# Decoder layer: constant products at the start, turned rows and low parts in another order, query low part moved within the pass

### What does this kernel compute?

```python
h = layernorm(x)
g, v, d = h @ Wg.T + bg, h @ Wv.T + bv, h @ Wd.T + bd
x = x + scan(0.001 + 0.998 * sigmoid(d), sigmoid(g) * tanh(v))
h = layernorm(x)
q, k, v = h @ Wq.T, ctx @ Wk.T, ctx @ Wv.T
dot = where(mask == 0, -inf, q @ k.T / sqrt(512))
x = x + softmax(dot) @ v
h = layernorm(x)
gate, up = silu(bitlinear(h, w_gate)), bitlinear(h, w_up)
out = x + bitlinear(gate * up, w_down)   # weights to -1, 0, 1 by their mean size; activations to 8 bits
```

### What does the change do?

TensorE first does 16 products of the identity with itself into a bank that nothing reads. The second product of Wq and Wk comes before the first two turned pieces, the third before the next two. ScalarE and VectorE make the parts of Wq and Wk for the later products before the parts of the first turned rows; VectorE does the first pair before it waits for the LayerNorm. In the recurrent stage pieces 4 and 5 are turned after step 1 and pieces 6 and 7 within step 2; ScalarE's high parts of them follow (pieces 6 and 7 at the beginning of its step 2). In the pass VectorE's query low part goes from the middle to the end. Functions and their work are otherwise as before.

```diff
@@ -646,14 +646,17 @@
                 pe.wait_ge(wabs_v, 2)
                 pe.matmul(wall[m], ones[:, :], wsum[:, m, :], start=True, stop=True).then_inc(wall_ready, 1)
 
+
+            for _ in range(16):
+                pe.matmul(psT[:, 0:P], ident[:, :], ident[:, :], start=True, stop=True)
             m_product(0)
+            m_product(1)
             turn_rows(0)
             turn_rows(1)
-            m_product(1)
+            m_product(2)
             for n in (2, 3):
                 pe.wait_ge(hT_ready, n - 1)
                 turn_rows(n)
-            m_product(2)
             m_product(3)
             pe.wait_ge(hT_ready, HB)
             for j in range(2 * KD - 1):
@@ -663,13 +666,13 @@
                     pe.wait_ge(tanh_ready, 3 * (j - 2) + 3)
                     weight_total(TOTAL_AT[j])
                 sru(j, 0, 1)
-                if j == 1:
-                    for n in (4, 5):
+                if j == 2:
+                    for n in (6, 7):
                         pe.wait_ge(hT_ready, n - 1)
                         turn_rows(n)
                 sru(j, 1, 3)
                 if j == 1:
-                    for n in (6, 7):
+                    for n in (4, 5):
                         pe.wait_ge(hT_ready, n - 1)
                         turn_rows(n)
                 elif j == 0:
@@ -956,9 +959,9 @@
 
             qk_parts_hi(1)
             qk_parts_hi(2)
+            qk_parts_hi(3)
             rows_hi(0)
             rows_hi(1)
-            qk_parts_hi(3)
             rows_hi(2)
             rows_hi(3)
             weights_hi(0, 0, 2)
@@ -968,10 +971,13 @@
             m_hi(3)
             weights_hi(1)
             for j in range(2 * KD - 1):
+                if j == 2:
+                    rows_hi(HB + 2)
+                    rows_hi(HB + 3)
                 sru_tanh(j)
-                if j < 2:
-                    rows_hi(HB + 2 * j)
-                    rows_hi(HB + 2 * j + 1)
+                if j == 1:
+                    rows_hi(HB)
+                    rows_hi(HB + 1)
                 if j + 2 < KD:
                     weights_hi(j + 2)
                 if j == 2 * KD - 2:
@@ -1242,16 +1248,16 @@
             dve.wait_ge(x_in[0], 32)
             for b in range(HB):
                 ln_stats(b, b)
+            qk_parts_lo(1)
             dve.wait_ge(rstd_ready, 1)
             normalise(0)
             normalise(1)
-            qk_parts_lo(1)
             qk_parts_lo(2)
+            qk_parts_lo(3)
             rows_lo(0)
             normalise(2)
             rows_lo(1)
             normalise(3)
-            qk_parts_lo(3)
             rows_lo(2)
             rows_lo(3)
             weights_lo(0, 0, 2)
@@ -1501,14 +1507,14 @@
                 copy_q3(f)
                 result(f - 1)
                 softmax_max(b + 1, 0)
-                if b < B - 2:
-                    q_lo(b + 2)
                 softmax_inv(b)
                 hidden_all(f)
                 quant_hidden(f, f % 2)
                 y_lo(b, 0)
                 softmax_max(b + 1, 1)
                 y_lo(b, 1)
+                if b < B - 2:
+                    q_lo(b + 2)
 
 
             dve.wait_ge(mask_in, 16)
```

### What does the profiler show before the change?

How to read it: one execution, slowest core, us unless ns; L and a number is a source line. 1 busy time by engine, 2 the same in 40 slices (tenths; PEclk the granted TensorE clock), 3 DMA queues, 4 the chain that set the end, 5 groups by cost and what they waited for, 6 DMA issues and landing times.

```text
span 303.4 us, 4086 instructions
## 1 busy us (share of the span) xinstructions
PE 277.2 (91%) x1464; PEld 205.8 (68%) x1464; DVE 227.8 (75%) x477; ACT 145.9 (48%) x231; POOL 100.9 (33%) x74
## 2 busy tenths in 40 slices
PE   0999999999998999898989899899989999987974
PEld 0589999999996875455567477577558668654552
DVE  1779788998885895226798986996996895829980
ACT  1456597722864323243439247446634826224530
POOL 2105570002001000041345942960971773700800
PEclk9999999999999999999999999999999999999999
DMA  7999990086089945466430417408317200010002
GB/s 211 387 312 392 364 382 9 1 300 255 0 275 321 342 172 176 125 210 180 181 113 0 130 42 247 134 2 274 106 43 232 83 15 0 1 31 0 1 1 63
DMA packets 23140, 46.38 MB, mean 153 GB/s; under 512 B 1307, under 2 KB 9499, under 8 KB 22095
## 3 DMA queue, kind: packets, MB, share of 16 engines
q1 hardware_dynamic: 23118, 46.11, 45.8%
HBM read 44.47 MB, written 1.64 MB: 152 GB/s over the span
## 4 chain that ended last, share of the span: by engine, by line
PE 73%; DVE 14%; issue 4%; ACT 4%; DMA 2%; POOL 0%; SPq 0%; DVEq 0%; ACTq 0%
PE bank L565 10%; PE bank L567 10%; PE bank L566 9%; PE bank L804 8%; PE bank L826 6%; PE bank L753 5%; PE psS L721 5%; PE psS L565 4%; PE psS L566 4%; PE psS L567 4%; DMA w_k<-in_Wk 2%; PE bank L575 2%; DVE hid L1423 2%; PE bank L816 1%; PE psS L584 1%
## 5 line engine op out<-in xcount | busy, mean ns | idle before, releaser
L511 POOL TENSOR_TENSOR ctxT_lo<-ctxT_raw,ctxT_hi 128x1448 fp32r<-128x1448 f32 (+1 forms) x10 | 32.8, 3283 | 57.7 <-ACT ctxT_hi L994 57.7
L518 POOL TENSOR_TENSOR ctx_lo<-ctx_raw,ctx_hi 128x1536 fp32r<-128x1536 f32 (+2 forms) x15 | 36.3, 2449 | 12.0 <-ACT ctx_hi L1001 12.0
L1050 ACT ACTIVATE tt<-bank,col 112x512 f32<-112x512 f32 (+1 forms) x26 | 17.9, 687 | 27.4 <-PE bank L804 26.2
L804 PE MATMUL bank<-w_gate,h3T 128*112 128x512 bf16 (+1 forms) x104 | 26.9, 381 | 3.6 <-DVE hid L1423 2.9
L826 PE MATMUL bank<-w_down,hidT 128*112 128x512 bf16 (+1 forms) x112 | 25.6, 380 | 1.4 <-ACT hidT L1067 1.4
L804 PE MATMUL bank<-w_up,h3T 128*112 128x512 bf16 (+1 forms) x104 | 26.7, 379 | 0.0
L565 PE MATMUL bank<-hT_hi,w_lo 128*128 128x400 f32 x64 | 22.6, 353 | 0.0
L567 PE MATMUL bank<-hT_hi,w_hi 128*128 128x400 f32 x64 | 22.1, 345 | 0.0
L566 PE MATMUL bank<-hT_lo,w_hi 128*128 128x400 f32 x64 | 22.1, 345 | 0.0
L804 PEld LDWEIGHTS bank<-w_gate,h3T 128*112 128x112 bf16 (+1 forms) x104 | 12.3, 124 | 14.1 <-DVE hid L1423 4.3
L826 PEld LDWEIGHTS bank<-w_down,hidT 128*112 128x112 bf16 (+1 forms) x112 | 13.4, 125 | 10.9 <-ACT hidT L1067 1.9
(11 more groups left out here) (203 smaller groups left out, 747.9 us busy)
## 6 DMA issues: line engine op xcount, KB each, us to landing
ctx_raw<-in_ctx_rows SPq DMA_DIRECT2D x7, 1280.0 KB
ctxT_raw<-in_ctx_cols SPq DMA_DIRECT2D x7, 724.0 KB, 4.6
ctxT_raw<-in_ctx_cols SPq DMA_DIRECT2D x7, 720.0 KB, 9.2
raw<-in_w_gateT SPq DMA_DIRECT2D x1, 4096.0 KB, 21.6
raw<-in_w_downT SPq DMA_DIRECT2D x1, 4096.0 KB, 14.9
w_down<-in_w_upT SPq DMA_DIRECT2D x2, 1024.0 KB, 22.7
raw_rest<-in_w_upT SPq DMA_DIRECT2D x2, 1024.0 KB, 22.0
x<-in_x SPq DMA_DIRECT2D x2, 672.0 KB, 10.1
```

What stands on the lines that cost most here:

```text
L511: pool.tensor_tensor(ctxT_lo[:, :, t0:t1], ctxT_raw[:, :, t0:t1], as_f32(ctxT_hi[:, :, t0:t1]), ALU.subtract).then_inc(ctxT_ready[hf], 1)
L518: pool.tensor_tensor(ctx_lo[par][0:r, j0:j1, :], ctx_raw[par][0:r, j0:j1, :], as_f32(ctx_hi[0:r, j0:j1, :]), ALU.subtract).then_inc(ctx_re ...
L804: mm = pe.matmul(gu_bank(f, c)[i][0:n, :], h3T[:, k, 0:n], w[:, k, c * 512:(c + 1) * 512], start=(k == 0), stop=(k == KD - 1))
L1050: act.activation(tt[c % 2][0:n, :], gu_bank(f, c)[0][0:n, :], ACT.Tanh, scale=sg[par][0:n, :]).then_inc(t_ready, 1)
```

### What were the times without the change?

| | before |
|---|---|
| median of 3 runs | 305.35 us |
| profiled execution | 305.39 us |
| its span | 303.4 us |
| TensorE busy | 277.2 us (91%) |
| VectorE busy | 227.8 us (75%) |
| ScalarE busy | 145.9 us (48%) |
| GpSimd busy | 100.9 us (33%) |

### Faster or slower?

Run time went up by 0.61%.

The changed kernel took 306.84 us, the median of 21 runs (305.48 to 308.58), against 304.98 us for the kernel before, run beside it (21 runs, 304.06 to 306.56). The ratio is 1.0061 with a 95% interval from 1.0042 to 1.0081: slower by some 0.6%. The profiled executions took 307.04 us with a span of 305.0 us, against 305.39 and 303.4 us (before). The mean granted clock of TensorE lies between 0.983 and 0.989 in all 21 executions of the changed kernel; in the profiled execution of the kernel before it is 0.999.

A forecast was written before the change was run, and what follows sets the result against it. TensorE, busy 91% of the span, was taken to set the time. From 305.35 us, 2.1 us were added for the start and recurrent stage together and 2.6 us taken off for the passes: about 304.9 us, range 303.0 to 307.0.

The forecast's parts named there:

- The start: TensorE's first products: constant products absorb the slow stretch, recurrent stage begins near 22.6 instead of 23.77 us, gain 1.2 us.
- The delay of the weight total: Recurrent stage: VectorE's sums come late, TensorE stalls 3.6 us; the start's gain is lost and 2.1 us more.
- The stage bound by TensorE: Whole kernel: TensorE sets the time, busy 91% of the span; the change touches three places where it waits or runs slowly.
- the slow pace behind the wait: After the 3.6 us stall: TensorE falls back to the slow pace for some 4 us, giving about 307 us.
- The passes: Three passes: moving VectorE's query low part to the end returns 2.6 us, with 0.3 us for a later LayerNorm.

### Why was the prediction wrong?

The forecast was 304.9 us, slightly faster than the kernel before. The kernel became slower, 306.84 against 304.98 us. The measured time lies inside the range that was given (303.0 to 307.0), but on the other side.

**The main cause.** The new order of the turned pieces 4 to 7 (here: rows 4 to 7) in the recurrent stage makes VectorE late: it gets through its sums of the weight sizes, and with them to the weight total, 26.83 us after the stage's start instead of 23.11. With the old order put back in the changed kernel, the rest of the change left in, that distance was 22.99 us and the kernel took 300.49 us (the kernel before, run beside it, took 305.23). With the new order alone put into the kernel before, it took 313.25 us. The old order thus makes the changed kernel 6.35 us faster. In the profiled executions that is 3.8 us of delay, 1.5 us of slow clock behind it, and 1.0 us by which the stage happened to begin earlier in the one than in the other.

**The start: right.** It was said that the constant products take the slow pace upon themselves, that the first product needs 3.4 us instead of 5.9, and that the stage begins near 22.6 instead of 23.77 us. It began at 22.63, and the first product took 3.6 us. That the start was hit to 0.03 us is partly luck: in the profiles of five other kernels with these constant products, all with the same start, the stage began between 21.39 and 22.32 us.

**The delay of the weight total: right in mechanism, a little small.** It was said that ScalarE's high parts of rows 6 and 7 stand behind its two sums, that VectorE's sums follow, that TensorE waits 3.6 us, and that the total moves 2.1 us later. TensorE waited 3.35 us, and VectorE's first addition moved from 46.88 to 49.46, 2.6 us later. VectorE's sums ended at 48.89 us, where 48.9 had been counted; but this end was set against 46.88 us, the addition of the kernel before, and the addition comes some 0.5 us behind the sums in both. With rows 4 and 5 back in time and only rows 6 and 7 behind the sums, the distance to the total was 26.92 us: that place is enough for the whole delay. But the late rows 4 and 5 cost 2.7 us alone, with rows 6 and 7 moved ahead of the sums; the prediction passed this over.

**The stage bound by TensorE: wrong, without changing the sum.** The prediction opened with TensorE as what sets the time. When the weight total was moved into step 3, so that TensorE had 4.4 us of useful products to make in place of the wait, it did not wait there and kept its clock, and the kernel still took 306.27 us: from the total to the last scan it was 38.5 us, with or without that lead. (The move itself made the total 0.8 us later.) The wait was a sign of VectorE's delay, and it cost time only by the slow clock behind it.

**The step that failed: the slow pace behind the wait was left out of the sum.** A fall to the slow pace was named as the strongest way to slower, with about 307 us, and the sum priced it at nothing. In the trace of the changed kernel the granted clock is 0.65 from 49.5 to 54 us, right behind TensorE's wait, and the way from the weight total to the last scan grows by 1.55 us. With the wait filled by 16 useless products the clock stayed at 1.00 there, and those 1.5 us were gone; that kernel took 304.73 us.

**The passes: right, sized too small.** It was said that the move of the query low part brings 2.6 us over three passes, with 0.3 us for a later LayerNorm already taken off. The three passes became 3.5 us shorter. At the pass's end VectorE made that part in 0.57 instead of 2.21 us, and still waited 1.4 to 1.7 us for TensorE afterwards.

**The last stage: not foreseen, and as large.** Behind the three passes, from the fourth tile's LayerNorm to the last result, the profiled execution lost 1.66 us more, at a granted clock of 0.59 between 280.6 and 284.6 us, behind the same pauses as in the kernel before. Of the six profiled kernels with the moved query part five have this stretch, of the two without it none. It need not come: two of the four executions with the old order of rows, the query part still moved, had a mean granted clock of 1.000. No run moved that part alone, so whether the shorter passes bring it is open.

The sum of the profiled executions is thus -1.14 + 3.72 + 1.55 - 3.51 + 1.66 = +2.28 us up to the last result, where -0.5 was forecast; the medians give 306.84 - 304.98 = +1.86. Of the 2.8 us between forecast and trace the slow pace behind the wait is 1.55 us, the last stage 1.66 us and the delay of the total 0.5 us; the passes gave back 0.9 us more than forecast.

### What carries over to other kernels?

Before work is moved on one engine, follow what stands behind it in the lists of the engines that wait for it: here rows that TensorE needed only later held up VectorE, whose list took 38.5 us from the weight total to the last scan. A wait of a busy engine is not yet the loss; a run that fills it with useful work tells whether that engine or the one that it waits for is the limit. And a wait of TensorE of 2.4 to 3.8 us must be priced with the slow stretch that can follow it: here some 1.5 us in three traces and 2.8 us in a fourth.

### What did the runs show of the hardware?

TensorE's granted clock fell after a wait of 3.35 us, and did not when the same wait was filled with products that nobody reads. It fell after a wait of 2.37 us too, in the kernel with rows 6 and 7 ahead of ScalarE's sums. The Trainium skill, TensorE: Matmul & The Clock Gate, Part 1, says that "the default state is throttled, and activity releases the throttle". The trace agrees: the clock fell to a mean of 0.65 after the wait of 3.35 us, and under the products that followed it was back at 1.00 from 54 to 60 us.

The constant products, the same 16 in each of six profiled kernels, took 6.61, 6.28, 6.07, 5.81, 5.24 and 5.20 us, so the start gains 1 us more or less from one execution to the next. In the two shortest a stretch of 1 us shows 7 of their instructions at first and 11 from 5.4 us on; in the longest it shows 6 or 7 up to 8.4 us. The granted clock reads 1.00 there in each, so only the pace shows the change. The same section of the Trainium skill says that the moment of the change varies from run to run, by half a microsecond. The pace in these traces agrees that it varies, but by more: from 5.4 us to beyond 8.4.

VectorE's scan took 0.99 us in the kernel before, and 1.84 us in the changed one at 40.64 us, where GpSimd was making weight low parts; at 51.13 us, where GpSimd had nothing to do, it took 0.99 us there too. Timeline of GpSimd, changed kernel:

```profile
30.65 5.67 POOL L504 TENSOR_TENSOR w_lo<-w_raw,w_hi 128x512 fp32r<-128x512 f32 x3 [0.20 <-ACT w_hi L937]
38.14 5.43 POOL L504 TENSOR_TENSOR w_lo<-w_raw,w_hi 128x512 fp32r<-128x512 f32 x3 [1.82 <-ACT w_hi L937]
```

In the kernel before these groups took 4.16 and 4.35 us. The query low part, 2.21 us beside GpSimd's low parts in the middle of the pass, took 0.57 us at its end, where GpSimd had nothing to do. The Trainium skill, SBUF — State Buffer, Who interferes with whom, says that a VectorE instruction with two inputs in SBUF contends with a GpSimd instruction that reads SBUF. The traces agree: both of these have two such inputs.
